# Attention's output projection as three split f32r products, behind the transposes of the FFN's result

## What was changed

`attn_out` goes from one f32 product to `parts3`. For that Wo is split at the start (copy on ScalarE, subtraction on GpSimd), and each block's oT is split as well: `out_high` on ScalarE into the buffer of x2's high part, `out_low` on VectorE into that of the low part, behind `normalise`. In all steps but the last, `attn_out` moves from ahead of `out2_turned` to behind it.

```diff
--- before.py
+++ after.py
@@ -97,6 +97,7 @@
 
         ffn_p = parts("ffn", [P, H_END])
         wqk_p = parts("wqk", [P, 2 * D])
+        wo_p = parts("wo", [P, D])
         bqk = sb("bqk", [P, 2])
         oh_e = sb("oh_e", [P, E2])
 
@@ -144,6 +145,7 @@
         oT = sb("oT", [P, G, P])
         x2T = sb("x2T", [D, TOK])
         x2p = parts("x2", [D, TOK])
+        op = x2p
 
 
         lowm = sb("lowm", [P, TOK])
@@ -210,6 +212,7 @@
         w2_ps, w2_sb, eob_sb, ids_sb = sem("w2_ps"), sem("w2_sb"), sem("eob_sb"), sem("ids_sb")
         x1h_sb, x1l_sb, wqk_sb, wqkl_sb = sem("x1h_sb"), sem("x1l_sb"), sem("wqk_sb"), sem("wqkl_sb")
         bqk_sb = sem("bqk_sb")
+        oh_high, ol_sb = sem("oh_high"), sem("ol_sb")
         ld_rw2 = [sem("ld_rw2_%d" % g) for g in range(G)]
         oh_sb, eoa_ps, eoa_sb = sem("oh_sb"), sem("eoa_ps"), sem("eoa_sb")
         st_w2 = sem("st_w2")
@@ -388,6 +391,8 @@
             pool.wait_ge(bqk_sb, HG)
             pool.wait_ge(wqk_sb, 1)
             pool.tensor_tensor(wqk_p[1][:, :], attn_s[:, A_Q:A_V], wqk_p[0][:, :], ALU.subtract).then_inc(wqkl_sb, 1)
+            pool.wait_ge(wqk_sb, 2)
+            pool.tensor_tensor(wo_p[1][:, :], attn_s[:, A_O:A_END], wo_p[0][:, :], ALU.subtract).then_inc(wqkl_sb, 1)
             spread_factors()
             weight_lows(0, H_FC1, 1, 0)
             pool.wait_ge(prep, P_BO)
@@ -473,6 +478,10 @@
                 at(act, ffo_ps, G * (i + 1))
                 act.activation(to, ps[:, :].rearrange("p (g d) -> p g d", d=D), ACT.Copy).then_inc(ffo_sb, 1)
 
+            def out_high(i):
+                at(act, o_sb, G // 2 * (i + 1))
+                act.activation(op[0][:, :], oT[:, :, :].rearrange("p g s -> p (g s)"), ACT.Copy).then_inc(oh_high, 1)
+
             def x2_high(i, x2T=x2T):
                 at(act, x2_sb, i + 1)
                 act.activation(x2p[0][:, :], x2T[:, :], ACT.Copy).then_inc(x2h_sb, 1)
@@ -496,6 +505,7 @@
             act.activation(ltab[:, :], ctab[:, :], ACT.Ln).then_inc(prep_act, 1)
             act.wait_ge(ld_attn, 16 * N_ATTN)
             act.activation(wqk_p[0][:, :], attn_s[:, A_Q:A_V], ACT.Copy).then_inc(wqk_sb, 1)
+            act.activation(wo_p[0][:, :], attn_s[:, A_O:A_END], ACT.Copy).then_inc(wqk_sb, 1)
             act.wait_ge(ld_ffa, 16)
             act.activation(ffn_p[0][:, 0:H_FC1], ffn_s[:, 0:W_EOB], ACT.Copy).then_inc(w_high, 1)
             act.wait_ge(prep_pool, 1 + Q4)
@@ -523,6 +533,7 @@
             expert_wo(7)
             act.wait_ge(prep, P_BO)
             act.activation(ffn_p[0][:, H_I:H_END], ffn_s[:, W_I:W_O], ACT.Copy).then_inc(w_high, 1)
+            out_high(0)
             queries(1)
             x2_high(0)
 
@@ -544,6 +555,7 @@
                 relu(n - 1, 2)
                 relu(n - 1, 3)
                 table(n, ACT.Gelu)
+                out_high(n)
                 if not next_block:
                     x2_high(n, x1T)
                 ffn_out(n - 1)
@@ -652,8 +664,8 @@
                 last.then_inc(pv_ps, 1)
 
             def attn_out(i):
-                at(pe, o_sb, G // 2 * (i + 1))
-                mm(pV[:, :], wo_s[:, :], oT[:, :, :], start=True, stop=True).then_inc(wo_ps, 1)
+                at(pe, oh_high, i + 1)
+                parts3(pV[:, :], whole(wo_p), whole(op), True, True, (ol_sb, i + 1)).then_inc(wo_ps, 1)
 
             def parts3(ps, w, x, start, stop, low=None):
 
@@ -797,7 +809,7 @@
             prepare_last_bias()
             pe.wait_ge(eoa_sb, 1)
             pooling(0)
-            pe.wait_ge(wqkl_sb, 1)
+            pe.wait_ge(wqkl_sb, 2)
             keys(0)
             queries(0)
             pe.wait_ge(prep, P_BO)
@@ -873,12 +885,11 @@
                 if next_block:
                     pooling(n + 1)
                 out2(n - 1, 3)
-                if next_block:
-                    attn_out(n)
-                else:
+                if not next_block:
                     low(n, pA0)
                 out2_turned(n - 1)
                 if next_block:
+                    attn_out(n)
                     queries(n + 1)
                     keys(n + 1)
                 else:
@@ -1082,6 +1093,10 @@
                 at(dve, on_sb, 2 * n + 2)
                 dve.transpose(oT[:, 2 * pair:2 * pair + 2, :],
                               on[:, :, :, :, :].rearrange("p t q a d -> p t (q a d)")).then_inc(o_sb, 1)
+
+            def out_low(i):
+                at(dve, oh_high, i + 1)
+                tt(op[1][:, :], oT[:, :, :].rearrange("p g s -> p (g s)"), op[0][:, :], ALU.subtract).then_inc(ol_sb, 1)
 
             def x2(i, x2T=x2T):
                 at(dve, wo_ps, i + 1)
@@ -1152,6 +1167,7 @@
             turn(0, 3)
             pool_weights(1, 1)
             normalise(0, 1)
+            out_low(0)
             x1(1)
             x2(0)
             keys(1, (0,))
@@ -1180,6 +1196,7 @@
                 if next_block:
                     pool_weights(n + 1, 1)
                 normalise(n, 1)
+                out_low(n)
                 if next_block:
                     x1(n + 1)
                     x3(n - 1)
```

## The computation

```python
x = x + pooled(x)                  # softmax pooling over allowed tokens, / count
# attention, 16 heads of 8, sparse or dense by sequence
Q, K, V = x @ Wq.T + bq, x @ Wk.T + bk, x @ Wv.T + bv
out = softmax(Q K / sqrt(8) + bias) V      # per head
x = x + (out @ Wo.T + bo)          # the product that the change is about
# FFN 128 -> 512 -> 128, relu, common and expert low-rank parts on both sides
x = x + ffn(x)
# gelu FFN 128 -> 512 -> 128, the last 32 output columns by expert
x = x + experts(x)
```

## Baseline

| what | value |
|---|---|
| median of 3 runs (lowest to highest) | 283.8 us (281.69 to 285.62) |
| the profiled execution: own time, span | 280.93 us, 279.2 us |
| PE (TensorE) busy | 248.1 us, 89% |
| DVE (VectorE) busy | 200.7 us, 72% |
| ACT (ScalarE) busy | 132.5 us, 47% |
| POOL (GpSimd) busy | 105.1 us, 38% |
| share of PE in the chain that ended last | 77% |
| share of DVE in that chain | 8% |

### Profiler output for the unedited kernel

One profiled execution on the slowest core, in us unless ns is written; L12 is line 12 of the kernel. 1 busy time (PEld: TensorE's weight loads), 2 busy tenths in 40 slices (PEclk: granted clock), 3 DMA queues, 4 the chain that ended last, 5 costly groups with the idle time before them and its releaser, 6 DMA issues.

```text
span 279.2 us, 13447 instructions
## 1 busy us (share of the span) xinstructions
PE 248.1 (89%) x5226; PEld 178.1 (64%) x5226; DVE 200.7 (72%) x397; ACT 132.5 (47%) x221; POOL 105.1 (38%) x203
## 2 busy tenths in 40 slices
PE   0088999878999899999999999999999999999976
PEld 0053634446867587768776877677767776668845
DVE  2964898799488877987698869886988699552031
ACT  4042274354348252935294529452945194516221
POOL 7050782327321632164216421642264226511350
PEclk9999799997999999999999999999999999999999
DMA  5979843467667705774577447644774676077511
GB/s 151 351 160 228 185 121 109 140 212 232 181 209 242 244 34 152 210 212 144 147 226 208 133 138 222 211 143 141 220 209 144 195 246 200 4 200 242 168 40 40
DMA packets 35953, 48.80 MB, mean 175 GB/s; under 512 B 11201, under 2 KB 16065, under 8 KB 35794
## 3 DMA queue, kind: packets, MB, share of 16 engines
q1 hardware_dynamic: 35922, 48.38, 60.1%
HBM read 44.17 MB, written 4.19 MB: 173 GB/s over the span
## 4 chain that ended last, share of the span: by engine, by line
PE 77%; DVE 8%; issue 5%; DMA 4%; POOLq 3%; SPq 1%; POOL 0%; ACT 0%; DVEq 0%
PE pB L709 9%; PE pB L660 8%; PE pB L664 7%; PE pB L661 6%; PE pB L742 6%; PE pV L650 5%; PE pX L635 4%; DMA ffn_s<-ffn_w_dram 4%; PE pB L777 3%; PE pX L664 3%; PE pX L660 3%; PE pV L656 3%; PE pX L661 3%; PE pB L778 3%; DVE sc L1061 3%
## 5 line engine op out<-in xcount | busy, mean ns | idle before, releaser
L368 POOL COPY rw<-e3t_s 128x128 f32 x128 | 38.5, 301 | 51.7 <-issue 43.1
L342 POOL TENSOR_TENSOR sc<-sc,rmax 128x512 f32<-128x512 f32 x32 | 33.6, 1049 | 58.3 <-DVE rmax L1064 58.0
L461 ACT ACTIVATE ex<-sc 128x512 f32<-128x512 f32 x32 | 20.1, 628 | 27.7 <-POOL sc L342 27.6
L742 PE MATMUL pB<-rw,hT 128*32 128x128 f32 x960 | 32.7, 275 | 0.6 <-issue 0.6
L742 PEld LDWEIGHTS pB<-rw,hT 128*32 128x32 f32 x960 | 25.0, 109 | 4.7 <-issue 3.9
L709 PE MATMUL pB<-rw,hT 128*32 128x128 f32 x896 | 27.5, 274 | 0.0
L660 PE MATMUL pB<-x_h,ffn_h 128*128 128x512 f32 x50 | 23.1, 462 | 3.4 <-DVE x_h L1115 2.4
L1061 DVE SCALAR_TENSOR_TENSOR sc<-pX,bias 128x512 f32<-128x512 f32 x32 | 21.7, 678 | 4.9 <-PE pX L635 4.7
L1054 DVE TENSOR_SCALAR kb<-pX,bqk,cols_s 128x512 f32<-128x512 f32 x32 | 24.2, 800 | 0.7 <-PE pX L664 0.7
L709 PEld LDWEIGHTS pB<-rw,hT 128*32 128x32 f32 x896 | 23.8, 110 | 1.0 <-issue 0.8
L465 ACT ACTIVATE hT<-pB 128x512 f32<-128x512 f32 x28 | 16.7, 595 | 15.0 <-PE pB L664 14.7
(11 more groups left out here) (185 smaller groups left out, 503.4 us busy)
## 6 DMA issues: line engine op xcount, KB each, us to landing
rw<-w_d SPq DMA_DIRECT2D x128, 256.0 KB, 3.0
rw<-fc2t_dram SPq DMA_DIRECT2D x4, 768.0 KB, 13.8
xT<-xt_dram SPq DMA_DIRECT2D x8, 256.0 KB, 2.9
xN<-xn_dram SPq DMA_DIRECT2D x8, 256.0 KB, 2.7
w_d<-rw SPq DMA_DIRECT2D x4, 512.0 KB, 3.2
out_dram<-o_s SPq DMA_DIRECT2D x7, 256.0 KB, 2.6
e3t_s<-e3t_dram SPq DMA_DIRECT2D x1, 1024.0 KB, 11.6
ffn_s<-ffn_w_dram SPq DMA_DIRECT2D x1, 896.0 KB, 11.1
```

Of the source, the lines that this page charges most:

```text
L342: pool.tensor_tensor(sc[:, g % 2, :, :], sc[:, g % 2, :, :], rmax[:, g % 2, :].unsqueeze(2).to_broadcast([P, H, S]), ALU.subtract).then_in ...
L368: pool.tensor_copy(rw[:, r, :, SHARED:D], e3t_s[:, bass.ds(e, 1), :, :].rearrange("p o c n -> p (o c) n"))\
L742: last = mm(ps[S * q:S * q + S, P * g:P * g + P], hT[:, c, tok], rw[:, Q4 * g + q, c, :], start=(c == 0), stop=(c == FC - 1))
```

## On the chip

The edit cost 1.6% of the run time.

The changed kernel takes 287.97 us, median of 10 runs (286.73 to 290.43), against 283.80 us before (10 runs, 281.48 to 286.24). The ratio is 1.0164, 95% interval 1.0117 to 1.0211: slower, by about 4.65 us as the ratio has it. The profiled execution took 288.49 us; that of the kernel before was a quick one, 280.93 us, so the two profiles lie further apart than the medians.

A forecast was written before the change was run, and what follows sets the result against it. It took TensorE to end last in the steady blocks, the chain of waits running through its products. Steady blocks 0, fill 1.5 and last block 0.8 sum to 2.3 us; 283.8 + 2.3 = 286.1 us, range 282.5 to 289.0.

The forecast's parts named there:

- Steady blocks: Each steady block: -0.36 for products, +0.67 for the eviction, -0.35 for fc1's waits, about 0 in sum.
- cheaper products: Output projection in a steady block's chain: three f32r products cost 0.69 us instead of 1.05, 0.36 saved per block.
- exposed eviction: Steady blocks: transposes stand directly behind the products feeding ScalarE's eviction, so TensorE stands about 0.67 us longer.
- end of waits ahead of fc1: Steady blocks: first fc1 products' waits of 0.28 and 0.43 us, about 0.4 in the chain, mostly go.
- Last block: Behind oT, copy and subtraction come ahead of the projection's last product: 0.8 us more, cheaper products taken off.
- Fill: Block 0: x1(1) must wait for ScalarE's copy (0.60) and the subtraction (0.69), with hand-overs about 1.5 us; TensorE waits for x1.
- way to over 2% slower: Six blocks: x3's earlier start frees nothing, VectorE's added 0.69 us is on the path; 292 us, over 2% slower given 0.08.
- faster way: Steady blocks: products still in the pipe hide the eviction's wait, each block keeps 0.36 us; 284 us in all.

## Review

### Why the prediction was right in its range and low by half

The prediction was 286.1 us, range 282.5 to 289.0, no change within 2% as the likeliest; measured were 287.97 us and 1.0164. Its sum named 2.3 us of loss where the ratio gives about 4.65.

The main cause is one wait in the fill, the start of the pipeline with block 0. There VectorE had begun x1, its first addition for the next block, right behind oT, the transposed attention result; with the split it waits for ScalarE's copy (0.63 us) and subtracts (0.69 us) first, and TensorE waits with it. With the split in block 0 alone the kernel before took 1.0119 (1.0049 to 1.0188) of its time; with only a copy and a subtraction put there, both unused, and no split product, 1.0101 (1.0049 to 1.0152), that is about 2.9 us (1.4 to 4.3); with the split in the six middle blocks, moved as in the change, and none in the first and last, 1.0011 (0.9957 to 1.0065). The kernel before, measured against itself, came out at 1.0063 (1.0016 to 1.0110), so none of these sizes is sharp.

Point by point:

- **Steady blocks, predicted 0: nearly right.** The prediction set cheaper products against the exposed eviction (ScalarE's copy of the FFN's result out of PSUM, which the transposes need) and the end of waits ahead of fc1. The products (0.70 for 1.05 us), the eviction (0.68 us from the end of `out2` to the transposes) and fc1's waits that go were all in the trace as told. What the sum left out: after a wait the four transposes take 0.66 us in the chain, not 0.44. A steady block became 0.1 us longer (28.15 to 28.21 us, before 28.05 to 28.12), not 0. With the projection left ahead of the transposes it takes 27.96 us, so the move costs 0.2 us a block and the split by itself gains 0.1, less than the 0.36 taken from cheaper products: the first product behind the small ones takes 0.43 us, not 0.23, and the four transposes 0.48, not 0.44.
- **Last block, predicted 0.8 us for the copy and the subtraction behind oT: right at the projection.** It ends 27.3 us behind the last x1, before 26.5. What of that reaches the end of the kernel no run shows alone.
- **Fill, predicted 1.5 us: the step that missed, by its size.** The wait itself was priced well: from oT to x1 went from 0.37 to 1.75 us, 1.4 us more. But the waits alone measured 2.9 us (1.0% of 284), with 1.4 just inside the interval. The profiles say more than 1.4 too: from the first x1 to the fourth the kernel with the waits alone took 82.8 us, the change 83.7, and the three profiled kernels without the waits 79.2, 80.9 and 80.7, so 1.9 to 3.5 us more for the waits alone. The prediction took a wait for its own length and added nothing for what follows it. That the measured time still lies within its range is owed to the range's width, not to a term of the sum.
- **What follows it.** In all four profiled kernels with that wait and no idle products against it, TensorE's granted clock fell to half (1.2 instead of 2.4 GHz) around it: in the change from 55 to 59 us, with oT at 52.4, in the kernel with the waits alone from 52 to 56, with oT at 50.4. In the kernel before, profiled twice, and in the one with f32 products in the first and last block it stayed at full speed there. Nor was it chance later: from 50 to 110 us each of the four has three stretches at half speed and a mean clock of 0.91, each of the three others one and 0.97. The mean granted clock of the runs was 0.971 in the change, 0.974 with the waits alone, 0.988 to 0.990 in the kernel before beside the experiments. At half speed a product steps by 0.43 instead of 0.23 us, so six of them lose 1.2 us. The Trainium skill, on its page "TensorE: Matmul & The Clock Gate", section "Part 1: The HAM clock gate", says that the slow clock is the resting state and that activity releases it; here the fall at the added idle time, and its absence with idle products in the gap, agree with that.
- **What stays open.** How much of the loss beyond the 1.4 us is half speed. Eight idle products in the fill (products whose results nobody reads) took its stretch away (clock 1.00 from 51 to 59 us) and the time stayed, ratio 1.0187 (1.0131 to 1.0243); stretches came later instead, and the mean clock from 50 to 110 us was 0.91 all the same. With 24 of them through the next step the ratio was 1.0074 (1.0023 to 1.0126), while the kernel before with its own 18 stood at 1.0030 (0.9992 to 1.0068); with no half speed in either, their first x1 to fourth took 82.6 and 80.8 us. That would leave 1.8 us for the waits themselves and the rest for the clock, but the medians of these two lie 4.2 us apart, no less than those of the change and the kernel before. The direction fits, the size isn't settled.

The parts add up: 2.9 us for the waits in the fill as measured alone, 0.8 in the last block, 0.1 in each of the six middle blocks, together 4.3 us; the medians differ by 4.2, and the ratio gives 4.65. That they meet so closely is partly luck, as the 2.9 stands for anything from 1.4 to 4.3.

The prediction's way to over 2% slower, an earlier x3 (VectorE's addition of the FFN's result) freeing nothing and VectorE's added subtraction on the path, did not come: fc1's products follow at 0.23 us without a wait. VectorE's added work in the steady blocks fell into its idle time ahead of x1: 2.3 us before, now 0.76 us, 0.69 us of subtraction and 0.87 us of waiting for the copy. Nor did its faster way, the eviction hidden by products still in the pipe: the transposes stand 0.68 us behind the end of `out2`.

### What to carry to other kernels

A pipeline's fill is not a steady block with other numbers: an engine that idles in the loop and so hides an added conversion may have no slack in the first block, where the same code is on the path. Where TensorE already waits often, look at its clock behind a new wait as well as at the wait's length: here 1.4 us of waiting measured about 2.9, and two more stretches at half speed came with it. Moving the late operation behind the early one does not undo it when both feed the next block; with x1 ahead of the subtraction and of block 0's projection, x2, the addition of that projection's result, came 3.5 us later and the time stayed (1.0175). And run the unchanged kernel against itself before a difference of 1% is explained: here that gave 0.6%.

### What the runs showed of the hardware

- The granted clock of the records isn't the whole truth. In the change it is 1.00 from 25 to 34 us:

```profile
25.00:34.00 9.00, 7.62 (x50) 6.35 (x50) 6.09 (x10) 1.28 (x2) 3.22 (x2) 1.00 1.10 209
```

  yet in the chain of the same stretch f32r products of 512 columns step by 0.43 us, the step of half speed:

```profile
29.77 0.43 PE pX L673
30.20 0.43 PE pX L676
30.62 0.43 PE pX L672
```

  The same Trainium skill page, in "Seeing it yourself", warns that the recorded clock events can be unreliable on trn2; this stretch agrees. Here the step between products shows the clock where the record does not. It likely explains as well why the first x1 came 0.9 us later in the change's profile (27.71 for 26.78 us): 24 of the pooling products ahead of it took 1.61 us in the chain, where 23 took 0.88 before. Wo's preparation isn't the cause, as with the same preparation the kernel with the projection ahead of the transposes had its first x1 at 26.32 us. The mean clocks above can miss stretches in the same way.
- One f32 product with a 128x512 operand costs 1.05 us in the chain of a steady block, three f32r ones 0.69 to 0.70, at full speed and behind other large products: three for 0.66 of the time of one.
- Twenty-nine runs of the kernel before, taken beside those of changed kernels, lie between 281.15 and 288.73 us, and a second copy of the same program came out at 1.0063 of the first. Between its profiled runs the step from the third x1 to the fourth alone varied by 1.2 us (29.38 and 30.59).
